# The small stages of two multi-head attention layers move out of the bank of the running maxima

**Profiler page.** How to read it: one execution, slowest core, us unless ns; L and a number is a source line. 1 busy time by engine, 2 the same in 40 slices (tenths; PEclk the granted TensorE clock), 3 DMA queues, 4 the chain that set the end, 5 groups by cost and what they waited for, 6 DMA issues and landing times. The chain is left out here.

```text
span 5185.6 us, 90841 instructions
## 1 busy us (share of the span) xinstructions
PE 4921.5 (95%) x36096; PEld 1985.6 (38%) x36096; DVE 4089.4 (79%) x5804; ACT 3334.6 (64%) x4562; POOL 531.1 (10%) x970
## 2 busy tenths in 40 slices
PE   4999999999999999999999999999699999999998
PEld 1223233322322323232332233222366666666665
DVE  4999998999999999999999999997355555555554
ACT  0777877777777777777777777878344444444443
POOL 3010001001001101100110110000110111011000
PEclk9999999999999999999999999999899999999999
DMA  3001000100100100010010001000000000000001
GB/s 69 1 1 29 2 1 15 15 1 8 22 1 1 22 8 1 12 18 2 1 24 6 2 15 15 1 2 1 7 1 1 1 1 1 1 1 1 1 1 37
DMA packets 49164, 45.64 MB, mean 9 GB/s; under 512 B 13410, under 2 KB 43364, under 8 KB 48740
## 3 DMA queue, kind: packets, MB, share of 16 engines
q1 hardware_dynamic: 48740, 39.83, 4.5%
HBM read 6.17 MB, written 4.72 MB: 2 GB/s over the span
## 5 line engine op out<-in xcount | busy, mean ns | idle before, releaser
L460 ACT ACTIVATE probs<-S 128x768 f32<-128x768 f32 x3456 | 2668.1, 810 | 818.1 <-PE S L702 798.8
L497 DVE TENSOR_REDUCE max_part<-M 128x2 f32<-128x1024 f32 (+1 forms) x1862 | 2266.1, 1217 | 198.0 <-PE M L665 194.5
L712 PE MATMUL O<-probs,v 128*32 128x384 f32 x13824 | 1475.4, 499 | 0.6 <-ACT probs L460 0.5
L665 PE MATMUL M<-ks,qs 48*128 48x512 f16 (+1 forms) x5760 | 1279.4, 366 | 107.7 <-DVE max_part L497 72.9
L507 DVE TENSOR_REDUCE max_part<-M 128x1 f32<-128x512 f32 (+1 forms) x1460 | 993.8, 681 | 51.7 <-PE M L665 51.7
L702 PE MATMUL S<-qs,ks 50*128 50x384 f16 x6912 | 988.6, 327 | 2.6 <-ACT probs L460 2.3
L665 PEld LDWEIGHTS M<-ks,qs 48*128 48x128 f16 x5760 | 320.6, 93 | 1472.8 <-DVE max_part L497 942.0
L1119 DVE TENSOR_REDUCE mxp<-S 128x2 f32<-128x1024 f32 (+1 forms) x432 | 400.4, 955 | 442.8 <-PE S L1281 432.5
L1300 PE MATMUL O<-prT,va 128*128 128x384 f32 x1728 | 685.7, 487 | 0.0
L1073 ACT COPY prT<-Tb 128x384 f32<-128x384 f32 x432 | 206.6, 478 | 603.4 <-PE Tb L1289 603.4
L702 PEld LDWEIGHTS S<-qs,ks 50*128 50x128 f16 x6912 | 347.0, 94 | 376.7 <-ACT probs L460 269.7
(11 more groups left out here) (130 smaller groups left out, 2039.8 us busy)
## 6 DMA issues: line engine op xcount, KB each, us to landing
ks<-k_part SPq DMA_DIRECT2D x192, 72.0 KB, 2.6
qs<-q_part SPq DMA_DIRECT2D x192, 72.0 KB, 2.7
qs<-neg_rows SPq DMA_DIRECT2D x384, 1.5 KB
out_dram<-X SPq DMA_DIRECT2D x4, 1152.0 KB, 10.2
wqkv<-in_L_conv_Wqkv_dram SPq DMA_DIRECT2D x1, 192.0 KB
wqkv<-in_L_conv_w_qkv_dram SPq DMA_DIRECT2D x1, 192.0 KB
wo<-in_L_conv_Wo_dram SPq DMA_DIRECT2D x8, 8.0 KB
wo<-in_L_conv_w_out_dram SPq DMA_DIRECT2D x8, 8.0 KB
```

The lines of the kernel that those rows point to most:

```text
L460: nc.scalar.activation(probs[:, kt % 2, 2 * hp:2 * hp + 2, :], S[:, 2 * hp:2 * hp + 2, 0:QC], ACT.Exp, scale=UNLIFT).then_inc(exp_done, 1)
L497: nc.vector.tensor_reduce(out, of, axis=AX.X, op=ALU.max).then_inc(a_done, 1)
L665: yield nc.tensor.matmul(M[:, bank, w * keys:(w + 1) * keys], qs[rows, r % 2, g, qc, pair, t * P:(t + 1) * P], ks[rows, r % 2, 2 * g + pai ...
L712: mm = nc.tensor.matmul(O[j * HCOL:(j + 1) * HCOL, 0:QC], v[:, r % 2, kt, g * HG + j, :], probs[:, kt % 2, j, :], start=(kt == 0), stop=(k ...
```

**Starting point.**

| | before |
|---|---|
| median time of 3 runs | 5190.75 us |
| the profiled execution, its own time | 5187.36 us |
| its span | 5185.6 us |
| busy: PE / VectorE / ScalarE / GpSimd | 95% / 79% / 64% / 10% |
| S to exponentials, ScalarE | 3456 x 810 ns |
| maxima of whole pieces, VectorE | 1862 x 1217 ns |
| maxima of half pieces, VectorE | 1460 x 681 ns |
| PE busy of 1000 us, from 2000 to 3000 us | 964.30 us |
| VectorE busy in the same 1000 us | 922.23 us |
| ScalarE busy in the same 1000 us | 759.64 us |

**Computes.**

```python
def multi_head(x, Wqkv, bqkv, Wo, bo):          # x: (4, 2304, 128)
    q, k, v = split(x @ Wqkv + bqkv, 3)         # 8 heads of 16
    s = einsum("bqhd,bkhd->bhqk", q, k) / 4
    a = softmax(s, axis=-1)                     # over 2304 keys
    return x + einsum("bhqk,bkhd->bqhd", a, v).reshape(x.shape) @ Wo + bo
```

**Patch.** M2 holds only half pieces now, so that every step has one A and one B piece (27 units over 18 steps). The small stages are "riders": three blocks of 128 columns, written by TensorE into the 128 spare columns behind the 384 score columns, two blocks (banks S0 and S1) in one step and the third (S0) in the next. They are issued at the end of the step before, behind the weighted sum. ScalarE copies each part out between its two exponentials of the step, and the next scores into S0 and S1 wait for that copy as well. What VectorE did from M2 (normalise, residual, adding the value bias) GpSimd does from the copies; VectorE keeps the reciprocal. The denominators come from three transposes of the summed tile and a strided copy, and no longer from a product with a selection matrix. The steps of the small stages are moved: the widening from 4 to 6, the projection from 6 to 9, the items from 8, 10, 16 to 4, 12, 16. The third block of a key or query item is now a product of its own, where one product had 384 columns.

```diff
+    assert 2 * NU == 3 * T
 
     FINISH_STEP = 11
+    PRE_STEPS = T + T - 1 - FINISH_STEP
+    PRE_ROWS = T + 3
+
+    def half_of(i):
+
+        return 3 * (i // 2) + 1, i % 2
+
+    def whole_of(i):
+        return 3 * (i // 2) + 2 * (i % 2)
+
+
+
+    DEN_STEP, WIDEN_STEP, Y_STEP, TR_STEP = 2, 6, 9, 14
+    ITEM_STEPS = (4, 12, 16)
 
 
...
+    def rider_from(n, kt):
         if kt == DEN_STEP and n:
             return "den", n - 1
         if kt == WIDEN_STEP and n:
             return "wide", n - 1
         if kt == Y_STEP and n and n % GROUPS == 0:
             return "y", n - 1
+        if kt == TR_STEP and n + 1 < N:
+            return "rows", n + 1
         if item_at(n, kt):
             return "item", item_at(n, kt)
+
+    RIDERS = [("item", (0, *i)) for i in ITEMS] + [("rows", 0)]
+    RIDERS += [rider_from(n, kt) for n in range(N) for kt in range(T) if rider_from(n, kt)]
+    RIDERS += [("den", N - 1), ("wide", N - 1), ("y", N - 1)]
+
+    def is_staged(user):
+        return user[0] in ("wide", "y") or user[0] == "item" and user[1][1] != "X"
+
+    def rider(n, kt):
+
+        if n >= 0 and rider_from(n, kt):
+            return rider_from(n, kt), 0
+        if n >= 0 and kt and rider_from(n, kt - 1) and rider_from(n, kt - 1)[0] != "rows":
+            return rider_from(n, kt - 1), 1
+
+
+
...
-        Z = M[:, 2, :]
+        RIDE = QC
...
+            def normalise(m):
+                user = "wide", m
+                pool.wait_ge(*left(user))
+                nc.gpsimd.tensor_tensor(o_norm[:, m % GROUPS, :], o_sb[:], stage[:, STAGE_NO[user] % STAGES, :],
+                                        ALU.mult).then_inc(stage_used, 1)
+
+            def residual(m):
+                user = "y", m
+                r, qc, _ = place(m)
+                b = r % NB
+                x_chunk = X[:, b * T + qc * QT:b * T + (qc + 1) * QT, :].rearrange("p t c -> p (t c)")
+                pool.wait_ge(*left(user))
+                nc.gpsimd.tensor_tensor(x_chunk, stage[:, STAGE_NO[user] % STAGES, :], x_chunk, ALU.add).then_inc(x_updated, 1)
+                pool.wait_ge(x_updated, (m + 1) // GROUPS)
+                pool.sem_inc(stage_used, 1)
+
...
+            def values(r, c):
+                layer, user = r // NB, ("item", (r, "V", c))
+                pool.wait_ge(*left(user))
+                for t in range(QT):
+                    ins_ = nc.gpsimd.tensor_tensor(
+                        v[:, r % 2, c * QT + t, :, 0:DH],
+                        stage[:, STAGE_NO[user] % STAGES, t * C:(t + 1) * C].rearrange("p (h d) -> p h d", h=HEADS),
+                        bv[:, layer, :].rearrange("p (h d) -> p h d", h=HEADS), ALU.add)
+                ins_.then_inc(stage_used, 1)
 
...
-            def copy_rows(m):
-                act.wait_ge(rows_ready, m + 1)
+            def take_rows(m):
+
                 if m:
                     act.wait_ge(rows_placed, m * 16 * NPART * 2)
-                nc.scalar.copy(neg_rows[:], Z[0:NPART * COMBOS, 0:P]).then_inc(rows_copied, 1)
-
-            copy_rows(0)
+                nc.scalar.copy(neg_rows[:], S[0:NPART * COMBOS, 0, RIDE:RIDE + P]).then_inc(rider_left, 1)
+
+            def take_den(m, blocks):
+
+                if m:
+                    act.wait_ge(inv_ready, m)
+                nc.scalar.copy(den_sb[:, blocks.start * HG:blocks.stop * HG].rearrange("p (t j) -> p t j", j=HG),
+                               S[:, 0:blocks.stop - blocks.start, RIDE:RIDE + P].rearrange("p t (j r) -> p t j r", r=HCOL)
+                               [:, :, :, DH]).then_inc(rider_left, 1)
+
+            def take(user, ride, of):
+
+                kind, what = user
+                if is_staged(user):
+                    out = stage[:, STAGE_NO[user] % STAGES, ride]
+                    if STAGE_NO[user] >= STAGES:
+                        act.wait_ge(stage_used, STAGE_NO[user] - STAGES + 1)
+                if kind == "item" and what[1] == "X":
+                    r, _, c = what
+                    out = xT[:, c * QC + ride.start:c * QC + ride.stop]
+                if kind == "item" and what[1] in "KQ":
+                    layer, which = what[0] // NB, "QK".index(what[1])
+                    ins_ = nc.scalar.activation(out, of, ACT.Identity, bias=head_bias[:, layer, which:which + 1],
+                                                scale=head_scale[:, layer, which:which + 1])
+                elif kind == "item" and what[1] == "X" and NORMED[what[0] // NB]:
+                    layer = what[0] // NB
+                    ins_ = nc.scalar.activation(out, of, ACT.Identity, bias=cols[:, layer, 3:4], scale=cols[:, layer, 2:3])
+                else:
+                    ins_ = nc.scalar.copy(out, of)
+                ins_.then_inc(rider_left, 1)
+
+            def take_part(user, part):
+                if user[0] == "rows":
+                    take_rows(user[1])
+                elif user[0] == "den":
+                    take_den(user[1], slice(2, 3) if part else slice(0, 2))
+                elif part == 0:
+                    take(user, slice(0, 2 * P), S[:, 0:2, RIDE:RIDE + P])
+                else:
+                    take(user, slice(2 * P, 3 * P), S[:, 0, RIDE:RIDE + P])
+
+            act.wait_ge(scales_set, 1)
+            for i, item in enumerate(ITEMS):
+                act.wait_ge(item_ready, i + 1)
+                take(("item", (0, *item)), slice(0, QC), S[:, i % 4, 0:QC])
+            act.wait_ge(rows_ready, 1)
+            take_rows(0)
             for n in range(N):
                 for kt in range(T):
-                    exp_tile(n, kt, 0)
-                    if kt == TR_STEP and n + 1 < N:
-                        copy_rows(n + 1)
-                    exp_tile(n, kt, 1)
+                    for hp in range(2):
+                        exp_tile(n, kt, hp)
+                        if hp == 0 and rider(n, kt):
+                            take_part(*rider(n, kt))
                     if kt == 0 and n:
                         copy_out(n - 1)
             copy_out(N - 1)
+            for i in range(6):
+                act.wait_ge(last_ready, i + 1)
+                take_part((("den", "wide", "y")[i // 2], N - 1), i % 2)
 
 
...
                 nc.vector.tensor_reduce(neg_max[:], max_part[:, m % GROUPS, :, :], axis=AX.X, op=ALU.max, negate=True).then_inc(neg_ready, 1)
 
             def invert(n):
-                dve.wait_ge(den_ready, n + 1)
-                nc.vector.reciprocal(den_inv[:], Z[:, 0:COMBOS]).then_inc(inv_ready, 1)
-
-            def normalise(n):
-                dve.wait_ge(wide_ready, n + 1)
-                nc.vector.tensor_tensor(o_norm[:, n % GROUPS, :], o_sb[:], Z[:, 0:QC], ALU.mult).then_inc(norm_done, 1)
-
-            def residual(n):
-                r, qc, _ = place(n)
-                b = r % NB
-                dve.wait_ge(y_ready, (n + 1) // GROUPS)
-                x_chunk = X[:, b * T + qc * QT:b * T + (qc + 1) * QT, :]
-                nc.vector.tensor_tensor(x_chunk, Z[:, 0:QC].rearrange("p (t c) -> p t c", c=C), x_chunk,
-                                        ALU.add).then_inc(x_updated, 1)
+                dve.wait_ge(*left(("den", n)))
+                nc.vector.reciprocal(den_inv[:], den_sb[:]).then_inc(inv_ready, 1)
 
             def row_stats(r, t):
+                dve.wait_ge(x_updated, (r - NB + 1) * NQC)
                 nc.vector.bn_stats(stats[:, t, :], X[:, r % NB * T + t, :]).then_inc(stats_in, 1)
...
+            for s in range(PRE_STEPS):
+                max_whole(s)
+                if s == T:
+                    max_finish(0)
+                max_half(s)
             for n in range(N):
                 r, k = divmod(n, NGRP)
                 rooted = r + 1 < ROUNDS and NORMED[(r + 1) // NB]
                 for kt in range(T):
-                    for i, (kind, what) in enumerate(WORK[n, kt]):
-                        piece(kind, what)
-                        if i == 0 and kt == FINISH_STEP + 1 and n + 1 < N:
-                            max_finish(n + 1)
-                    if not WORK[n, kt] and kt == FINISH_STEP + 1 and n + 1 < N:
+                    s = PRE_STEPS + n * T + kt
+                    if s < N * T:
+                        max_whole(s)
+                    if kt == FINISH_STEP + 1 and n + 1 < N:
                         max_finish(n + 1)
+                    if kt == DEN_STEP + 2 and n:
+                        invert(n - 1)
+                    if s < N * T:
+                        max_half(s)
                     if rooted and k == STATS_GROUP:
                         row_stats(r + 1, kt)
                         if kt:
@@ -645,8 +656,6 @@
                         elif kt <= ROOT_LINKS:
                             root_link(r + 1, kt - 1)
             invert(N - 1)
-            normalise(N - 1)
-            residual(N - 1)
 
 
...
+            def banks_left(n, kt):
+
+                if (n, kt) == (0, -1):
+                    pe.wait_ge(*left(("rows", 0)))
```

(188 more changed lines are left out.)

144 lines of the change are left out of this document (35 added, 109 removed).

**Predicted.** TensorE and VectorE were taken to share the limit: 9.3 x 1.74 + 8.7 x 1.64 + 3.5 = 34.0 us a group, 35.3 with ScalarE's 1.3, against 37.0; about 210 us saved over 96 groups gave 4,980 us (4,895 to 5,100).

**Outcome.** The edit saved 1.7% of the run time.

| | before | after |
|---|---|---|
| median time | 5188.56 us (4 runs) | 5101.67 us (4 runs) |
| ratio of the times, 95% interval | | 0.9833, 0.9819 to 0.9847 |
| profiled execution, its own time | 5187.36 us | 5103.61 us |
| its span | 5185.6 us | 5101.9 us |
| first exponential of the loop starts at | 136.5 us | 120.6 us |

The change made the kernel 86.9 us (1.7%) faster, well short of the 210 us that were forecast. The spans of the two profiled executions differ by 83.7 us. By the times of the exponentials these fall apart so: 15.9 us ahead of the loop, 73.6 us in the 96 groups of the loop (from first to last exponential, 3508.3 us before), less 5.8 us given back behind it. A group took 36.5 us on average before and 35.8 after.

The account below looks back on a forecast made before the run.

Parts of the forecast that it names:

- TensorE needs 1.64 us a step and VectorE 1.74, and a rider's products come on top: Loop steps: VectorE's 1.74 us is the floor, TensorE needs 1.64 us, and small-stage products add 3.5 us a group.
- The count of the riders: Small stages in 12 groups: 24 denominators and widenings, 6 projections, 16 items, 12 rows; 42 us, in 8.7 of 18 steps.
- The step from the sum to the forecast: From 35.3 us a group against 37.0, saving 1.7 to 3.0 us, to about 210 us over 96 groups.
- ScalarE's copies lie near TensorE's pace: Rider steps: the next scores wait for ScalarE's copy; an estimated 0.15 us a rider step, 1.3 us a group.
- The change takes this work from VectorE: Loop: VectorE no longer empties M2, part of 5.7 us a group of small-stage cost, and every step gets one A, one B.
- The pace before, 37.0 us a group: Loop before the change: 27 sums copied in 1,000 us, so 37.0 us a group, against 31.3 us for eighteen bare steps.
- The rival, 5,290 us: Rider steps: exponential, copy, next scores set the pace, 2.5 us or more each, 38 us a group; chance of slower 0.09.

**Why the prediction was wrong.**

The forecast was 4,980 us (4,895 to 5,100); 5101.67 us were measured, just above the range. The direction was right, the gain forecast, 210 us, was 2.4 times the 86.9 us measured. The steps that failed are the count of the items and the step from the prediction's own sum to its forecast, about 50 us each.

The main cause of the outcome: the kernel gains because the small stages (denominators, their widening, the projection, the row of the maxima, the items) no longer share a bank with the half pieces of the maxima; for the row of the maxima alone the traces show 0.54 us a group, and the rest of the gain is only in part explained (below). It gains little because they are now "riders": TensorE writes them behind the scores in blocks of 128 columns, two blocks in one step and the third in the next, and ScalarE copies them out. Those products still lie on TensorE's path, and it waits for some of the copies. With the first two of the three blocks of 84 key and query items left out, the changed kernel took 5054.05 us, 47.6 us less. With plain copies for the items and one column in each copy of an item, a widening or a projection it took 5012.11 us, 89.6 us less.

- **TensorE needs 1.64 us a step and VectorE 1.74, and a rider's products come on top.** Right. Leaving out the first two blocks of a key or query item, 0.64 us of products, gave 0.57 us an item.
- **The count of the riders.** Wrong. The prediction counted 16 items a round; there are 24. In its own sum 24 items make 49 us of products in 12 groups where 42 was written (its terms add to 41), and 10 steps a group that carry a rider in place of 8.7: 8 x 1.74 + 10 x 1.64 + 4.1 + 1.5 = 35.9 us a group, where 35.3 was written. The kernel after took 35.9 to 36.0 us a group in the first three rounds and 36.3 in the next four, which carry items of the layer with a norm. In the 84 groups of these rounds the miscount is about 50 us.
- **The step from the sum to the forecast.** Wrong. The sum ended at 35.3 us a group, 1.7 us less than before, but the forecast took 2.2 us (210 us), between the sum with ScalarE's share (1.7) and the sum without it (3.0). That is another 0.5 us a group, about 48 us, argued from nothing in the profile. ScalarE's share was real.
- **ScalarE's copies lie near TensorE's pace, 0.15 us a rider step, 125 us in all.** The right kind, and roughly the size: 89.6 us came off with copies of one column, each of which still takes 0.15 us. The prediction gave all copies one duration. In fact the key and query items were taken with a scale and a bias from memory, 0.19 us more each time, and 0.38 us a pair: with plain copies in their place (and for the input items of the layer with a norm, which were taken the same way) the kernel took 5060.93 us, 40.7 us less. An item of that kind cost 1.07 us beyond a group's other work before the change and 1.37 us after it (a group with three of them against the same group of the last round, which has none: 38.7 - 35.5 before, 38.8 - 34.7 after). For 84 items the change thus loses about 25 us.
- **"The change takes this work from VectorE."** As a reason for the gain, wrong. In the kernel before, with VectorE's part of the small stages cut to one column, the time stayed at 5187.77 us, and VectorE's 37.9 us of saved work in 1,000 us turned into 38.5 us of waiting for TensorE.
- **The pace before, 37.0 us a group.** Right for the stretch that it was read from (37.05 us in rounds 4 to 7, 36.7 to 36.8 in the first three), but the whole loop averages 36.5 us, since groups of the last round have no items (34.5 us). By the prediction's sum with 24 items, and none in the last round (33.7 us a group; 33.6 measured), the loop after would average 35.6 us, 0.9 us less than before. Measured: 0.8 us.
- **The start, not foreseen.** 15.9 of the 83.7 us by which the spans differ came ahead of the loop. The items of the first round used one bank in turn with VectorE, and TensorE's first whole piece of the maxima started at 88.90 us; after the change they go around four banks with ScalarE emptying them, and that piece starts at 72.86 us, after 10.19 us of waiting for DMA. The lead was kept to the first exponential. The bank is not the only difference: these products also ran at a slower pace before than after (last section). How the lead divides between the two was not tried.
- **The rival, 5,290 us, with rider steps of 2.5 us or more.** Did not come about: a step in which a key item begins took 2.3 to 2.5 us, one with denominators 1.9 to 2.1; behind the first steps of the loop only the projection's first step, 2.97 us, is clearly longer than 2.5. Its mechanism, the third block waiting for ScalarE's copy, is there. Beyond the 0.78 us that it needs without a wait, the block came 0.3 us later where the copy has a scale and a bias from memory, about 0.1 us later where it has none, and not later for denominators.

Where the gain in the loop comes from is known in place and only in part in cause. In the last round, which has no items on either side, a group went from 34.50 to 33.63 us. Over 96 groups this would be 84 us; the dearer key and query items take 25 of it back, and the other 15 of the 73.6 us measured were not traced.

Two places stand out in a group without items or projection (the sixth of that round, 34.06 us before and 32.76 after, its steps from exponential to exponential). The first is the row of the maxima. Its step and the one behind it took 2.01 and 2.10 us and now take 1.72 and 1.85, 0.54 us less, and so in each of the first ten groups of that round. Timeline of the kernel before in that group:

```profile
3437.77 0.09 PEld L693 LDWEIGHTS M<-identb,neg_parts 128*24 128x24 f16 x1 [0.48 <-DVE max_part L507]
...
3438.48 0.24 ACT L473 CAST neg_rows<-M 24x128 f16<-24x128 f32 x1
...
3438.98 0.11 PEld L665 LDWEIGHTS M<-ks,qs 48*128 48x128 f16 x3 [0.62 <-ACT neg_rows L473]
...
3439.41 0.69 DVE L507 TENSOR_REDUCE max_part<-M 128x1 f32<-128x512 f32 x1 [0.56 <-PE M L665]
```

The row stands in the bank of the half pieces, the half piece behind it can only start when ScalarE has copied the row, and VectorE stands idle for 0.56 us until that piece is there. In the kernel after, the half piece starts 0.05 us after VectorE's reduction of the one before has ended (3351.98 and 3352.03 us), and VectorE does not wait. The row displaces no piece in either kernel, so here the wait of 0.56 us in the shared bank accounts for the 0.54 us. Over 96 groups they are 52 of the 84 us. This is read from the traces; no run changed it alone.

The second is the denominators. Their step took 3.44 us with an extra whole and half piece in it, and is now two of 2.05 and 1.90. Over the whole loop before, a step with an extra pair took 3.45 us for denominators, keys, queries, values and inputs alike, where the same steps without one took 2.13 to 2.51 us; there were 135 pairs. This is how displaced pieces would look if they were the cost. The other candidate is again the place in the step and the wait in the bank. Timeline of the kernel before around such a stage:

```profile
2206.57 0.39 PE L665 MATMUL M<-ks,qs 48*128 48x512 f16 x2
...
2206.80 0.33 PE L702 MATMUL S<-qs,ks 50*128 50x384 f16 x2
...
2207.16 0.74 PEld L720 LDWEIGHTS M<-den_sel,o_sb 128*128 128x128 f32 x6 [0.48 <-DVE max_part L507]
2207.17 0.83 PE L720 MATMUL M<-den_sel,o_sb 128*128 128x4 f32 x6
...
2207.93 0.34 PE L702 MATMUL S<-qs,ks 50*128 50x384 f16 x2
```

The denominators are loaded 0.36 us after the first pair of scores began, where a pair needs about 0.16, since VectorE's reduction of the half piece in the same bank ended at 2207.11. The next whole piece starts at 2208.98: a step of 2.41 us, without a half piece in it. How what is left of the 84 us divides between the extra pieces, this wait and the cheaper denominators was not tried and stays open.

**What to carry to other kernels.**

Count the users of a shared resource from the shapes in the code (how many blocks, how many kinds) before multiplying by a duration: here TensorE's durations were about right, and one count cost 50 us. Let the forecast be the sum; another 48 us came from leaving it. Time on an engine that is off the path is worth nothing when it is removed: 37.9 us less work of VectorE in 1,000 us, with all waits kept, left the time at 5187.77 us. Cut an engine's work to one column in this way before moving it. Where small results are copied between two large activations and the next product waits for the copy, the copy's length counts (0.19 us less of copy brought that product 0.19 us forward); keep scales and biases out of that instruction, if another engine has room for them. Look for who hands a shared bank to whom: a row of 0.24 us to copy kept VectorE waiting for 0.56 us.

**What the runs showed of the hardware.**

Both kernels ran TensorE at the lower of its two clock levels (1.2 GHz, where the higher is 2.4) for most of the stretch ahead of the loop. The windows do not show it for both. Windows (busy time of PE, PEld, DVE, ACT, POOL, then the granted clock) of the kernel after, TensorE's wait for DMA and a stretch in which only maxima are computed, and then of the kernel before, such a stretch:

```profile
62.67:72.86 10.19, 0.00 (x1) 0.03 (x1) 0.00 (x0) 1.91 (x4) 7.49 (x19) 0.68 0.67 101
...
88.00:100.00 12.00, 7.21 (x18) 1.24 (x18) 11.34 (x14) 0.00 (x0) 0.00 (x0) 0.50 0.00 0
```

```profile
104.00:136.00 32.00, 19.91 (x59) 3.79 (x61) 30.30 (x35) 0.26 (x1) 0.85 (x4) 1.00 0.00 0
```

The 1.00 of the kernel before is no measurement: its trace holds no record of the clock ahead of 147.1 us, and a stretch without a record is printed as full clock. The durations tell the level. The first weighted sums of the loop, first after, then before, and one at full clock in the loop after:

```profile
123.15 1.50 PE L729 MATMUL O<-probs,v 128*32 128x384 f32 x8
...
139.05 1.51 PE L712 MATMUL O<-probs,v 128*32 128x384 f32 x8
...
2001.27 0.85 PE L729 MATMUL O<-probs,v 128*32 128x384 f32 x8
```

In the kernel after, the granted clock was 0.50 from 66.3 to 131.1 us. TensorE had stood idle from 62.67 us when it fell, waiting 10.19 us for the DMA that stacks queries and keys, and before it rose it was busy 9.72 of the 10 us from 120 on. In the kernel before the sums get short at 147 us, after 9.72 busy us of the 10 from 136 on. VectorE was busy 11.34 of 12 us and 30.30 of 32 while only maxima were computed, so there the low clock cost little in either. The second and third step of the loop took 3.04 us in both.

Ahead of that the kernels differ. Products of the items of the first round, by line, ahead of the loop; the kernel before, then after; and the line of the kernel before from 2000 to 3000 us:

```profile
L757 PE MATMUL M<-xT,wqkv 128*128 128x384 f32 x24 | 19.8, 928 | 9.1 <-DVE unsplit L576 8.5 <-DVE xT L571 0.7
...
L784 PE MATMUL S<-xT,wqkv 128*128 128x128 f32 x72 | 10.0, 297 | 2.2 <-ACT stage L505 2.2
...
L757 PE MATMUL M<-xT,wqkv 128*128 128x384 f32 x58 | 26.5, 538 | 1.1
```

Before, such a product took 928 ns there and 538 ns in the loop, where the clock is recorded as 1.00; after, the products of 128 columns took 297 ns, as in the loop (303 ns over the whole kernel), and the clock is recorded as 1.00 from 42.4 us to 66.3. So the change also moved the first round's items to the higher level.
